# Fourier-gated convolution block: second inversion at unit 7, projection thirds at units 4, 6 and 8, first image's front slots in pairs

**Profiler page.** How to read it: one execution, slowest core, us unless ns; L and a number is a source line. 1 busy time by engine, 2 the same in 40 slices (tenths; PEclk the granted TensorE clock), 3 DMA queues, 4 the chain that set the end, 5 groups by cost and what they waited for, 6 DMA issues and landing times.

```text
span 9506.8 us, 193289 instructions
## 1 busy us (share of the span) xinstructions
PE 8186.9 (86%) x68304; PEld 4586.6 (48%) x68304; DVE 5347.7 (56%) x7025; ACT 3770.0 (40%) x5412; POOL 3690.3 (39%) x2637
## 2 busy tenths in 40 slices
PE   1999999999368898898989898898989889898996
PEld 1444444444245455555545555555555555554542
DVE  2222222222257676767767676766767676776762
ACT  0101110110245555555555555555555545555541
POOL 2112211221144454545444444544444444544441
PEclk5999999999589999999999999999999999999998
DMA  5464556543155898989888898989888898998898
GB/s 94 71 106 82 84 99 106 91 84 55 45 125 140 243 256 254 259 255 254 261 247 249 256 259 249 257 253 265 253 249 254 253 252 255 253 262 250 254 290 315
DMA packets 1295485, 1934.06 MB, mean 203 GB/s; under 512 B 113473, under 2 KB 901057, under 8 KB 1278081
## 3 DMA queue, kind: packets, MB, share of 16 engines
q1 hardware_dynamic: 1073408, 1280.71, 55.1%
q10 hardware_dynamic: 221184, 641.83, 21.1%
HBM read 1141.36 MB, written 780.93 MB: 202 GB/s over the span
## 4 chain that ended last, share of the span: by engine, by line
issue 37%; POOL 25%; PE 6%; DVE 3%; DMA 2%; ACT 1%; SPq 0%; POOLq 0%; ACTq 0%; DVEq 0%
POOL gs L852 15%; POOL y L847 7%; POOL xn L841 3%; PE dw L1184 2%; DMA yt<-Y 1%; PE front L1143 1%; DVE cw L1007 1%; PE pd L1203 1%; PE front L1153 1%; PE pd L1199 0%; PE mid L1169 0%; DVE f L1036 0%; DVE g L1058 0%; SPq L743 0%; DMA xin<-xs 0%
## 5 line engine op out<-in xcount | busy, mean ns | idle before, releaser
L1184 PE MATMUL dw<-ct,cw 128*128 128x363 f16 x18432 | 3267.9, 325 | 0.0
L852 POOL TENSOR_TENSOR gs<-g,gs 128x1104 f16<-128x1104 f32 x768 | 1853.9, 2414 | 2431.2 <-ACT gs L941 2431.2
L1184 PEld LDWEIGHTS dw<-ct,cw 128*128 128x128 f16 x18432 | 1695.3, 99 | 1368.1 <-issue 496.1
L569 PE MATMUL psC<-xn,c_Wc 128*128 (+1 forms) x9216 | 2041.7, 384 | 132.7 <-DVE img L508 89.4
L1058 DVE TENSOR_TENSOR g<-dw,g 128x363 f32<-128x363 f32 x2304 | 1198.5, 529 | 607.9 <-PE dw L1184 470.4
L847 POOL TENSOR_TENSOR y<-unfolded,y 128x512 f16<-128x512 f32 x768 | 1048.4, 1388 | 1237.8 <-ACT y L929 1237.8
L569 PEld LDWEIGHTS psC<-xn,c_Wc 128*128 128x128 f16 x9216 | 902.3, 98 | 1260.6 <-issue 132.8
L935 ACT ACTIVATE g<-mid,c_w1g 128x363 f32<-128x363 f32 x2304 | 1175.6, 557 | 805.1 <-PE mid L1169 706.3
L941 ACT ACTIVATE gs<-g 128x1104 f16<-128x1104 f32 x768 | 861.0, 1121 | 1533.9 <-DVE g L1058 1411.6
L1007 DVE TENSOR_TENSOR cw<-c_tabs,c_cmask 128x1024 f16<-128x1024 f16 x768 | 1320.0, 1719 | 0.0
L508 DVE TENSOR_TENSOR img<-psC,img 128x512 f32<-128x512 f32 x256 | 176.7, 690 | 1578.8 <-PE psC L569 1302.2
(11 more groups left out here) (98 smaller groups left out, 5573.1 us busy)
## 6 DMA issues: line engine op xcount, KB each, us to landing
Gd<-gs SPq DMA_DIRECT2D x768, 552.0 KB, 6.3
gt<-Gd ACTq DMA_DIRECT2D x768, 552.0 KB, 6.4
ct<-Y SPq DMA_DIRECT2D x384, 576.0 KB, 10.1
Y<-y SPq DMA_DIRECT2D x768, 264.0 KB, 9.0
yt<-Y ACTq DMA_DIRECT2D x768, 264.0 KB, 8.2
img<-in_x SPq DMA_DIRECT2D x32, 2048.0 KB, 24.1
raw<-in_x SPq DMA_DIRECT2D x64, 1024.0 KB, 18.0
xs<-img SPq DMA_DIRECT2D x128, 512.0 KB, 9.9
```

The lines of the kernel that those rows point to most:

```text
L569: last = nc.tensor.matmul(psC[:, p, :], a["Wc"][:, wi, si * 4 + kw, :], view(xn[b][:], di * (RP + 2) * FR_W + (c * 4 + si) * FR_W + kw, [[ ...
L852: nc.gpsimd.tensor_tensor(gs[S % 3][:, 1], g[S % 2][:], gs[S % 3][:, 0], ALU.subtract).then_inc(glo, 1)
L1184: last = nc.tensor.matmul(dw[:, b, 0:NB], cw[S % 3][:, wi, q, :], view(ct[G % 3][:], s * Y1W + b * NB + (q // 2) * TP + q % 2, [[1, NB]]), ...
```

**Timings so far.**

- median of 3 runs: 9515.73 us (9506.77 to 9524.1)
- profiled execution, its own time: 9508.92 us
- its span: 9506.8 us
- granted TensorE clock over the span: 0.939 of full speed
- TensorE (PE) busy: 8186.9 us, 86%
- VectorE (DVE) busy: 5347.7 us, 56%
- ScalarE (ACT) busy: 3770.0 us, 40%
- GpSimd (POOL) busy: 3690.3 us, 39%

**Task.**

```python
def reference(x, L0_conv_gates, L1_conv_w_in, L1_conv_fft_w, L1_conv_w1, L1_conv_w3, L1_conv_w5, L1_conv_w_out):
    # x: 16 x 64 x 128 x 128, float32; P = 16, HID = 192
    x = x + _L0_conv_ref(_gn(x), L0_conv_gates)       # 4x4 convolution with a synthesized 64x64 weight
    x = x + _L1_conv_ref(_gn(x), L1_conv_w_in, ...)   # the block below
    return x

def _L1_conv_ref(x, w_in, fft_w, w1, w3, w5, w_out):
    x = _conv(x, w_in, 0, 1)                          # 1x1, 64 -> 192 channels
    xp = x.reshape(b, c, hp, P, wp, P).transpose(0, 1, 2, 4, 3, 5)
    xf = jnp.fft.rfft2(xp) * fft_w                    # 16x16 patches, filter per channel
    x = jnp.fft.irfft2(xf, s=(P, P)).transpose(0, 1, 2, 4, 3, 5).reshape(b, c, h, w)
    x1, x3, x5 = _conv(x, w1, 0, c), _conv(x, w3, 1, c), _conv(x, w5, 2, c)   # depthwise
    g = jax.nn.gelu(x1, approximate=False)
    return _conv(jnp.concatenate([g * x3, g * x5, x1], axis=1), w_out, 0, 1)  # 576 -> 64 channels
```

**Patch.** The second slot's second phase (`inverse`, `evens`, `unfold`, or `transform` and `spectrum`) stands at unit 7 in place of unit 8 on all engines. The projection thirds stand after units 4, 6 and 8, in place of 0, 5 and 8; in every fifth half-step a fourth stands after unit 1, in place of 3. VectorE's second normalisation of a half-step stands at unit 6 in place of 7. For the first image, passes 0 to 2 are written in pairs of slots: the slots of a pair alternate between two sets of buffers (`Spare`; the second set lies in `mid`, `gt`, `res`, idle at that time), and the waits on the slot before (`until`) become waits on the slot two before (`back`). In pass 0 the pairs are also interleaved with the normalisation of the next pair.

```diff
-STEP_AT = {at: t for t, at in enumerate((H, v) for H in range(1, 16) for v in ((0, 3, 5, 8) if H % 5 == 0 else (0, 5, 8)))}
+STEP_AT = {at: t for t, at in enumerate((H, v) for H in range(1, 16) for v in ((1, 4, 6, 8) if H % 5 == 0 else (4, 6, 8)))}
...
+Spare = namedtuple("Spare", "front fx f32 tmp even")
...
+        spare = {1: Spare(front=mid[:], fx=view(gt[0][:], 0, [[GW, 2], [512, 2], [1, 512]]),
+                          f32=view(res[0][:], 0, [[512, 2], [1, 512]]), tmp=view(res[0][:], 1024, [[512, 2], [1, 512]]),
+                          even=view(res[1][:], 0, [[1, 512]])),
+                 0: Spare(front=front[:], fx=fx[:], f32=f32[:], tmp=tmp[:], even=even[:])}
...
+        def early(n, F):
+
+            return isinstance(n, int) and n == 0 and F < 3
+
+        def held(n, F, s):
+
+            return s % 2 if early(n, F) else 0
+
+        def back(n, F):
+
+            return 2 if early(n, F) else 1
...
             def filtered(n, F, s):
                 act.wait_ge(fm, filt_no(n, F, s) + 1)
-                until(act, pb, slot_no(n, F, s))
-                nc.scalar.activation(fx[:, 0], f32[:], ACT.Copy).then_inc(ahi, 1)
+                until(act, pb, slot_no(n, F, s) + 1 - back(n, F))
+                b = spare[held(n, F, s)]
+                nc.scalar.activation(b.fx[:, 0], b.f32, ACT.Copy).then_inc(ahi, 1)
...
-                        if has_front and v in (3, 8):
+                        if has_front and v in (3, 7):
                             (evens if F else spectrum)(*((fn, F, s) if F else (fn, s)))
...
-            for qq in range(4):
-                scale(0, qq)
-                norm(0, 2 * qq)
-                norm(0, 2 * qq + 1)
-            for s in range(8):
-                turned(0, s)
-                spectrum(0, s)
+            for qq in range(5):
+                if qq < 4:
+                    scale(0, qq)
+                    norm(0, 2 * qq)
+                    norm(0, 2 * qq + 1)
+                if qq:
+                    for s in range(2 * qq - 2, 2 * qq):
+                        turned(0, s)
+                    for s in range(2 * qq - 2, 2 * qq):
+                        spectrum(0, s)
             for F in range(1, 3):
-                for s in range(8):
-                    filtered(0, F, s)
-                    evens(0, F, s)
-                    unfold_high(0, F, s)
+                for pair in range(4):
+                    for s in range(2 * pair, 2 * pair + 2):
+                        filtered(0, F, s)
+                    for s in range(2 * pair, 2 * pair + 2):
+                        evens(0, F, s)
+                    for s in range(2 * pair, 2 * pair + 2):
+                        unfold_high(0, F, s)
...
-                        if has_front and v in (3, 8):
+                        if has_front and v in (3, 7):
                             if F:
                                 unfold(fn, F, s)
...
-                        if first is not None and v in (4, 7):
-                            norm(n + 1, first + (v == 7))
+                        if first is not None and v in (4, 6):
+                            norm(n + 1, first + (v == 6))
...
             def expand(n, F, s):
-                pe.wait_ge(freed, slot_no(n, F, s))
+                pe.wait_ge(freed, slot_no(n, F, s) + 1 - back(n, F))
+                b = spare[held(n, F, s)]
...
-                        if has_front and v in (3, 8):
+                        if has_front and v in (3, 7):
                             if F:
                                 inverse(fn, F, s)
...
             for F in range(1, 3):
-                for s in range(8):
-                    expand(0, F, s)
-                    inverse(0, F, s)
+                for pair in range(4):
+                    for s in range(2 * pair, 2 * pair + 2):
+                        expand(0, F, s)
+                    for s in range(2 * pair, 2 * pair + 2):
+                        inverse(0, F, s)
```

More of the change, by code:

```diff
@@ L15 @@
+from collections import namedtuple
 from contextlib import ExitStack
@@ L690, in mirrored, with unfolded @@
             return view(ap, 31 * 16 + 3, [[-16, 32], [4, 4], [-1, 4]])
-        def unfolded(e):
-            return tmp[:, e, :].rearrange("p (x a b) -> p x a b", x=16, a=2)
+        def unfolded(e, b):
+            return spare[b].tmp[:, e, :].rearrange("p (x a b) -> p x a b", x=16, a=2)
+        def early(n, F):
[4 more added lines that the diff above has]
+            return 2 if early(n, F) else 1
         def slot_no(n, F, s):
@@ L846, in unfold_low @@
                     pool.wait_ge(yhi, 2 * filt_no(n, F, s) + e + 1)
-                    last = nc.gpsimd.tensor_tensor(placed(s, 1, e), unfolded(e), placed(s, 0, e), ALU.subtract)
+                    last = nc.gpsimd.tensor_tensor(placed(s, 1, e), unfolded(e, held(n, F, s)), placed(s, 0, e), ALU.subtract)
                 last.then_inc(ylo, 1)
@@ L907, in turned @@
                 act.wait_ge(pa, Q + 1)
-                until(act, pb, Q)
-                nc.scalar.activation(fx[:, 0], front[:], ACT.Copy).then_inc(ahi, 1)
+                until(act, pb, Q + 1 - back(n, 0))
+                b = spare[held(n, 0, s)]
+                nc.scalar.activation(b.fx[:, 0], b.front, ACT.Copy).then_inc(ahi, 1)
             def spectrum(n, s):
                 act.wait_ge(pb, slot_no(n, 0, s) + 1)
-                nc.scalar.activation(patches(0, s), front[:].rearrange("p e (x f) -> p e x f", x=4), ACT.Copy).then_inc(bhi, 1)
+                nc.scalar.activation(patches(0, s), spare[held(n, 0, s)].front.rearrange("p e (x f) -> p e x f", x=4), ACT.Copy).then_inc(bhi, 1)
             def filtered(n, F, s):
                 act.wait_ge(fm, filt_no(n, F, s) + 1)
-                until(act, pb, slot_no(n, F, s))
-                nc.scalar.activation(fx[:, 0], f32[:], ACT.Copy).then_inc(ahi, 1)
+                until(act, pb, slot_no(n, F, s) + 1 - back(n, F))
+                b = spare[held(n, F, s)]
+                nc.scalar.activation(b.fx[:, 0], b.f32, ACT.Copy).then_inc(ahi, 1)
             def evens(n, F, s):
                 act.wait_ge(pb, slot_no(n, F, s) + 1)
-                until(act, freed, slot_no(n, F, s))
-                nc.scalar.activation(even[:], front[:, 0, :], ACT.Copy).then_inc(bhi, 1)
+                until(act, freed, slot_no(n, F, s) + 1 - back(n, F))
+                b = spare[held(n, F, s)]
+                nc.scalar.activation(b.even, b.front[:, 0, :], ACT.Copy).then_inc(bhi, 1)
             def unfold_high(n, F, s):
@@ L928, in unfold_high @@
                 for e in range(2):
-                    nc.scalar.activation(placed(s, 0, e), unfolded(e), ACT.Copy).then_inc(yhi, 1)
+                    nc.scalar.activation(placed(s, 0, e), unfolded(e, held(n, F, s)), ACT.Copy).then_inc(yhi, 1)
             def gelu(n, S, b):
@@ L1024, in turned_low @@
                 dve.wait_ge(ahi, operand_no(n, 0, s))
-                nc.vector.tensor_tensor(fx[:, 1], front[:], fx[:, 0], ALU.subtract).then_inc(ready, 1)
+                b = spare[held(n, 0, s)]
+                nc.vector.tensor_tensor(b.fx[:, 1], b.front, b.fx[:, 0], ALU.subtract).then_inc(ready, 1)
             def spectrum_low(n, s):
                 dve.wait_ge(bhi, operand_no(n, 0, s))
-                nc.vector.tensor_tensor(patches(1, s), front[:].rearrange("p e (x f) -> p e x f", x=4), patches(0, s),
+                nc.vector.tensor_tensor(patches(1, s), spare[held(n, 0, s)].front.rearrange("p e (x f) -> p e x f", x=4), patches(0, s),
                                         ALU.subtract).then_inc(freed, 1)
@@ L1033, in weigh @@
                 dve.wait_ge(pa, operand_no(n, F, s))
-                until(dve, ready, operand_no(n, F, s) - 1)
+                until(dve, ready, operand_no(n, F, s) - back(n, F))
+                b = spare[held(n, F, s)]
                 for mh in range(2):
-                    last = nc.vector.tensor_tensor(f32[:, mh, :].rearrange("p (a c) -> p a c", c=C),
-                                                   front[:, mh, :].rearrange("p (a c) -> p a c", c=C),
+                    last = nc.vector.tensor_tensor(b.f32[:, mh, :].rearrange("p (a c) -> p a c", c=C),
+                                                   b.front[:, mh, :].rearrange("p (a c) -> p a c", c=C),
                                                    view(a["wf"][:], mh * HID + (F - 1) * C, [[0, 8], [1, C]]), ALU.mult)
@@ L1042, in weighed_low @@
                 dve.wait_ge(ahi, operand_no(n, F, s))
-                nc.vector.tensor_tensor(fx[:, 1], f32[:], fx[:, 0], ALU.subtract).then_inc(ready, 1)
+                b = spare[held(n, F, s)]
+                nc.vector.tensor_tensor(b.fx[:, 1], b.f32, b.fx[:, 0], ALU.subtract).then_inc(ready, 1)
             def unfold(n, F, s):
                 dve.wait_ge(bhi, operand_no(n, F, s))
[L1047 to L1051, removed]
+                until(dve, ylo, filt_no(n, F, s) + 1 - back(n, F))
+                b = spare[held(n, F, s)]
```

(58 more changed lines are left out.)

**Outcome.** The kernel needs nearly the same time, 0.18% less.

The changed kernel takes 9499.9 us (median; 9480.57 to 9513.81), the kernel before 9515.92 us (9506.77 to 9524.1): ratio 0.9982, 95% interval 0.9974 to 0.9991. It is faster by about 16 us, where 220 us were forecast.

What follows compares the result with a forecast made beforehand. TensorE was taken to set the pace, stalling on the hand-over of the one set of front banks. 9515 less 115 us ahead of the body and 105 us in it gave about 9295 us, range 9140 to 9410.

Steps and rivals of the forecast that it cites:

- The first term: Ahead of the body, passes 0 to 2 of the first image: about 115 us off, all on the path.
- The second: In the body: 7 us off an image, 105 us over 15 images, of at most 44 us an image.
- 75 us off TensorE's waits in passes 1 and 2: Ahead of the body: 75 of 91.8 us of waits go, as TensorE works on the pair's other slot meanwhile.
- 40 us off pass 0: Pass 0 waits 61.2 us; three of four pairs run inside the gaps but hold up ScalarE's next scaling.
- the wait for freed banks: In the body: 28 us of the at most 44 us an image; only a part expected to go.
- the wait for the first projection operands: In the body: 6.6 us, should mostly go, as the first third comes four units later.
- The mechanism that the prediction gave as the limit: In the body: the unit gained after the second inversion is taken from the gap ahead, so stalls partly move there.
- the way to end slower: Tighter gaps ahead of both inversions and VectorE's normalisation cost TensorE 9 us an image, 135 us: about 9535 us; slower 0.05.
- TensorE's four long waits: Half-steps with a normalisation: they hang on GpSimd (13.1 us of VectorE's idle time), which the new order does not shorten.

**Why the prediction was wrong.**

The forecast was 9295 us: 115 us won ahead of the body, where the first image's front passes run alone, and 7 us won in each of 15 images of the body, 105 us. The kernel took 9499.9 us, 0.2% less than before. The first term came out near, at 129.4 us. The second is the step that failed, and it had the wrong sign: an image of the body takes 430.3 us in the mean where it took 423.2 us, 7 us more in place of 7 us less.

**Main cause: loads that the change moved without naming them.** The projection thirds (the output projection of the image before, cut into 48 pieces) stand at the units of one list, and the change moved these units. SyncE, which issues transfers, reads the list too and releases by it the loads of the residual rows. So the second residual load of an image (1 MB) now goes out 5.9 us ahead of the load of the next image's last quarter (1 MB) in place of 23.0 us; that second load lands after 19.5 us in place of 14.9 us; ScalarE, whose scaling needs it, stands 10.2 us in place of 4.3 us (one image each; over the body 155.9 us in place of 58.2 us), and the other engines wait behind it. With the residual loads alone put back the kernel took 9418.65 us, 0.9% below the kernel before where the whole change is 0.2% below; with the residual loads alone moved in the kernel before, it took 9589.75 us against 9500.18 us, 90 us slower. The prediction read the change on TensorE, ScalarE and VectorE only, and no term or rival of it spoke of SyncE.

**The pairs ahead of the body: the sum came out near, its make-up did not.** 75 us off TensorE's waits in passes 1 and 2 and 40 us off pass 0 were forecast. The body begins 129.4 us earlier, and with the pairs alone the kernel took 9376.86 us against 9500.18 us, 1.3% less by these medians (ratio 0.9853). Passes 1 and 2 gave 81.2 us, but only 59.5 us of them are waits (TensorE's idle time fell from 91.8 to 32.3 us), 15 us less than forecast. The other 21.7 us are TensorE's busy time (80.2 to 58.5 us), as the granted clock rose from 0.65 to 0.83 of full speed in these passes: 18 of the 32 groups of 24 matmuls take 1.51 us, their time at 2.4 GHz, where 26 of 32 took some 2.7 us, their time at 1.2 GHz. Pass 0, whose slots now run while the loads of the next quarter are under way, gave 48.2 us: 39.9 us of idle time, as forecast, and 8.3 us of busy time (clock 0.54 to 0.64). The prediction had no term for the clock, so that the sum was reached is in part luck.

**The gaps between the front phases: a loss in place of a gain.** A front slot of the next image has two phases on TensorE; before the first it waits for the banks that the slot before must free, before the second (the inversion, in the filter passes) for its operand. The prediction took off 7 us an image, most of it from the wait for freed banks and the wait for the first projection operands. With the residual loads put back, the body's new order is slower than the old one by 42 us (9418.65 against 9376.86 us for the pairs alone). In the two traces, one execution each, the first image, which has no thirds, is 5.2 us longer and the next 14 are 1.1 us longer each, 20 us together. So the loss is shown, at some 20 us by these traces and some 40 us by the medians. The mechanism that the prediction gave as the limit is what happened, only fuller: between 3200 and 8800 us the waits for freed banks, in the filter passes and in pass 0, fell by 246 us (221.4 to 38.7 and 124.4 to 60.9 us) and the wait for the inversion's operand rose by 331 us (43.3 to 374.8 us). With the inversion and the normalisation a unit earlier and the thirds left where they were, the kernel took 9422.22 us, so that this loss comes with the inversion and normalisation and not with the thirds. As the way to end slower, the prediction named 9 us more an image from these gaps; that was too high for them, and the 7 us more an image came for the larger part from the loads.

**The wait for the first projection operands: moved, not removed.** 6.6 us an image were to go mostly, as the first third comes four units later. TensorE's wait for projection operands did go (98.6 to 15.8 us, 3200 to 8800 us). But ScalarE still issues the first three pairs of these loads where it did, and its copies stand behind the issues. In half-step 1 of an image of the changed kernel the six issues take 6.6 us (ACTq: first and last; then what ScalarE, VectorE and TensorE do next):

```profile
6007.76 0.34 ACTq L908 DMA_DIRECT2D gt<-Gd  x1
...
6013.79 0.60 ACTq L910 DMA_DIRECT2D yt<-Y  x1
6014.57 1.12 ACT L965 ACTIVATE gs<-g 128x1104 f16<-128x1104 f32 x1 [6.30 <-issue]
...
6016.65 1.04 ACT L941 ACTIVATE fx<-f 128x1024 f16<-128x1024 f32 x1
...
6017.73 1.93 DVE L1076 TENSOR_TENSOR fx<-f,fx 128x1024 f16<-128x1024 f32 x1 [6.03 <-ACT fx L941]
...
6019.72 2.74 PE L1198 MATMUL front<-c_Bi,fx 128*128 128x128 f16 x24 [5.60 <-DVE fx L1076]
```

The inversion there waits 5.0 us in the mean of the images, which was 0. The third at unit 0 had hidden the same hold-up behind its own wait: with the thirds back at their old units the inversion there waits 0 again, and TensorE's wait for projection operands is 108.6 us.

**The half-steps with a normalisation: right for VectorE, not for TensorE.** The prediction held that TensorE's four long waits there hang on GpSimd and stay. VectorE's wait for GpSimd did not shorten, it went from 13.1 to 20.2 us in one image: the second normalisation stands a unit earlier, and GpSimd's part was not moved. But TensorE's four waits, ahead of the first slots of half-steps 3 to 6, fell from 17.5 to 7.3 us an image (means of 13 images). Waits ahead of the second phases in half-steps 2, 3 and 5 came in their place: some 13 us an image with the residual loads put back, where they were 3 us.

**What to carry to other kernels.**

A table of positions is read by every engine that loops over it: before it is changed, list each reader and what it releases there, the queue that only issues transfers first of all, and look which large loads come to stand in front of a load that someone waits for. Moving a phase of a ring of short phases by one unit won nothing here: the gap that grew and the gap that shrank are parts of one chain. The second set of banks ahead of the body, which lets TensorE work on another slot meanwhile, won 1.3 to 1.5%. Where waits go, the granted clock is to be read before and after: at the higher clock TensorE's busy time gave 30 of the 129 us won ahead of the body.

**What the runs showed of the hardware.**

A 1 MB load that goes out 4.5 us behind another of the same issuing engine lands late: it landed after 21.7 us in the kernel before with late residual loads, where the same load had landed after 14.9 us with 23.0 us between them, and after 5.7 us (the third quarter of the same image) with no load of this size just ahead. In the first two cases a group of eight stores of `Y` stands ahead as well. The Trainium skill, "DMA: Bandwidth & Descriptors", section "Queues, rings and completion order", says that on each DMA engine the descriptors of one issuing engine's queue are taken in ring order; the three landings agree with it.

VectorE's subtraction for the low operand takes 1.23 us where GpSimd is idle at its start (181 times between 3200 and 8800 us of the changed kernel, 1.21 to 1.23 us), and 2.77 us in the mean, at most 3.35 us, where it begins while GpSimd is at work (131 times). Half-step 3 of the changed kernel:

```profile
6075.82 2.27 POOL L873 TENSOR_TENSOR gs<-g,gs 128x1104 f16<-128x1104 f32 x1
...
6076.04 3.13 DVE L1076 TENSOR_TENSOR fx<-f,fx 128x1024 f16<-128x1024 f32 x1 [1.58 <-ACT fx L941]
6078.05 4.24 POOL L862 TENSOR_TENSOR xn<-eo,xn 128x512 f16<-128x512 f32 x2
...
6093.67 1.23 DVE L1076 TENSOR_TENSOR fx<-f,fx 128x1024 f16<-128x1024 f32 x1 [0.68 <-ACT fx L941]
```

The slow one ends 1.1 us after GpSimd's first instruction, and GpSimd's next two together take 4.24 us where they take 2.26 us otherwise. This lies on the chain ahead of the inversion that the new order leaves less room for: its mean over 3200 to 8800 us was 1.70 us in the kernel before and 1.88 us in the changed one. The Trainium skill, "SBUF — State Buffer", section "SBUF: two separate sides", says that a VectorE instruction with two inputs in SBUF and a GpSimd instruction that reads SBUF share a port pair by an exclusive lock, so that the later one waits for the whole instruction of the other; these rows, where both inputs of the subtraction lie in SBUF, agree with it.
